# A state-space scan in four token quarters instead of two halves, with the layer norms' last power moved over the stage borders

## What was changed

The state space goes over the tokens in four quarters of 512, and a unit is both channel blocks of one state row, again 1024 elements wide, so that there are again 64 units. Buffers that are read while the next quarter is prepared (u, gate, delta, delta·u, and the projection) exist twice; the decays have two buffers in PSUM; one PSUM bank is left free for the prologue. The prologue of the next quarter is cut into pieces that the engines issue at fixed units of the running quarter, and the gating, output projection and residual of the quarter before are done in the same way. The rows of B are picked out by one f32 matmul in place of two bf16 matmuls over three parts, so that the split falls away; Relu of softplus goes from VectorE to ScalarE, and delta·u of quarters 1 to 3 goes to GpSimd. At the borders between layers, the power of the last group moves behind the border (`last_power`), and only the last group's normalization waits for it. In the attention the bias is added batch by batch on GpSimd, and GpSimd's clearing of buffers waits for the normalization; in the first mixture of experts the final scaling goes to ScalarE and its gain to GpSimd.

```diff
-def normed_group(nc, m, g, normed):
-
+def last_power(nc, m, power):
+
+    tiles = slice((GROUPS - 1) * GT, GROUPS * GT)
+    nc.gpsimd.tensor_tensor(m.rstd[:, tiles], m.ve[:, tiles], m.mhalf[:, tiles], ALU.pow).then_inc(power, 1)
+
+
+def normed_group(nc, dve, m, g, power, normed):
+
+    if g == GROUPS - 1:
+        dve.wait_ge(power, 1)
...
 def state_space(nc, m):
...
-    UNITS, SLOTS, ROWS_AHEAD, B_AHEAD, LEAD = CH * NST, 6, 8, 3, 4
+    QUARTERS, QB, SLOTS, LEAD, LAG, PAIRS = GROUPS, BATCH // GROUPS, 8, 4, 2, NST // 2
+    BY_POOL = [n for n in range(NST) if n % 3 == 2]
+    B_ROW, DECAYS, ACCUMULATED, FREE = 0, 1, 5, 7
+    CONVOLVED_AT, OUT_AT, XD_AT, Z_AT, RES_AT = (0, 2), 3, 5, (7, 8), (10, 12)
+    U_AT, CROW_AT, ABS_AT, LN_AT, GATE_AT = (2, 4), 7, (9, 10), 12, (13, 15)
+    Y_AT, X_AT, DELTA_AT, DU_AT, POWER_AT = 1, 4, 12, 12, 5
...
+        pick = sb("pick_rows", [96, NST, P])
...
+        delta = sb("delta", [P, 2, CH, BANK])
+        t_abs = sb("t_abs", [P, CH, BANK])
+        t_relu = sb("t_relu", [P, CH, BANK])
+        y = sb("y_gated", [P, CH, BANK])
+        du = m.xn[:].rearrange("p (i c a) d -> p i c (a d)", i=2, c=CH)
+        cs = sb("c_rows", [P, NST, BANK])
+        bs = sb("b_rows", [P, len(BY_POOL), BANK])
+        hs = sb("h_state", [P, SLOTS, CH * BANK])
...
+        def decay_banks(unit):
+            return ps[:, DECAYS + 2 * (unit % 2):DECAYS + 2 * (unit % 2) + CH, :]
...
+                for q in range(QUARTERS):
+                    sp.wait_ge(s["ss_crow"], q + 1)
+                    sp.dma_start(bc_dram[q], xd[DTR:96, q % 2, :]).then_inc(s["ss_cput"], 16)
+                    sp.wait_ge(s["ss_cput"], 16 * (q + 1))
+                    for k in range(PAIRS):
+                        if q:
+                            sp.wait_ge(s["ss_hc"], NST * (q - 1) + 2 * k + 2)
+                        sp.dma_start(cs[:, 2 * k:2 * k + 2, :],
+                                     on_all_partitions(bc_dram[q, NST + 2 * k:NST + 2 * k + 2])).then_inc(c_got[k], 16)
+                        for n in (2 * k, 2 * k + 1):
+                            if n in BY_POOL:
+                                j = BY_POOL.index(n)
+                                if q:
+                                    sp.wait_ge(s["ss_dbp"], len(BY_POOL) * (q - 1) + j + 1)
+                                sp.dma_start(bs[:, j, :], on_all_partitions(bc_dram[q, n])).then_inc(b_got[j], 16)
...
+                for unit in range(QUARTERS * NST):
+                    q, n = divmod(unit, NST)
+                    if n % 2 == 0:
+                        pool.wait_ge(c_got[n // 2], 16 * (q + 1))
+                    pool.wait_ge(s["ss_h"], unit + 1)
+                    h = hs[:, unit % SLOTS, :].rearrange("p (c t) -> p c t", c=CH)
+                    nc.gpsimd.tensor_tensor(h, h, cs[:, n:n + 1, :].to_broadcast([P, CH, BANK]), ALU.mult)\
+                        .then_inc(s["ss_hc"], 1)
+                    if n == DU_AT and q + 1 < QUARTERS:
+                        pool.wait_ge(s["ss_delta"], q + 2)
+                        nc.gpsimd.tensor_tensor(du[:, (q + 1) % 2], delta[:, (q + 1) % 2], u[:, (q + 1) % 2], ALU.mult)\
+                            .then_inc(s["ss_du"], 1)
+                    if unit + LEAD < QUARTERS * NST and by_pool(unit + LEAD):
+                        spread_b(unit + LEAD)
+                    if n == POWER_AT and q:
+                        group_power(nc, pool, m, q - 1, s["ss_stats"], s["ss_power"])
...
+                def make_delta(q):
+                    dve.wait_ge(s["ss_ln"], q + 1)
+                    nc.vector.tensor_tensor(delta[:, q % 2], t_relu[:], t_abs[:], ALU.add).then_inc(s["ss_delta"], 1)
+
+                def gated(q):
+                    dve.wait_ge(s["ss_acc"], NST * (q + 1))
+                    nc.vector.tensor_tensor(y[:], states, gate[:, q % 2], ALU.mult).then_inc(s["ss_y"], 1)
+
+                def add_to_residual(q):
+                    dve.wait_ge(s["ss_o"], q + 1)
+                    x = m.x[:, q * GT:(q + 1) * GT, :].rearrange("p t d -> p (t d)")
+                    nc.vector.tensor_tensor(x, x, ps[:, FREE, :], ALU.add).then_inc(s["ss_x"], 1)
+                    residual_stats(nc, dve, m, q, s["ss_stats"], s["ss_x"], q + 1)
...
+                dve.wait_ge(s["ss_gate"], CH)
+                zeros(1)
+                dve.wait_ge(s["ss_abs"], 2 * CH)
+                zeros(0)
+                make_delta(0)
+                dve.wait_ge(s["ss_delta"], 1)
+                nc.vector.tensor_tensor(du[:, 0], delta[:, 0], u[:, 0], ALU.mult).then_inc(s["ss_du"], 1)
+                for unit in range(QUARTERS * NST):
+                    q, n = divmod(unit, NST)
+                    h = hs[:, unit % SLOTS, :]
+                    if by_pool(unit):
+                        dve.wait_ge(s["ss_dbp"], spread(unit) + 1)
+                    else:
+                        dve.wait_ge(s["ss_du"], q + 1)
+                        dve.wait_ge(s["ss_pick"], picked(unit) + 1)
+                        if unit >= SLOTS:
+                            dve.wait_ge(s["ss_acc"], unit - SLOTS + 1)
+                        nc.vector.tensor_tensor(h.rearrange("p (c t) -> p c t", c=CH), b_row, du[:, q % 2], ALU.mult)\
+                            .then_inc(s["ss_dbu"], 1)
+                        dve.wait_ge(s["ss_dbu"], picked(unit) + 1)
+                    dve.wait_ge(s["ss_da"], CH * (unit + 1))
+                    nc.vector.tensor_tensor_scan(h, decay_banks(unit).rearrange("p c t -> p (c t)"), h, 0.0, ALU.mult,
+                                                 ALU.add).then_inc(s["ss_h"], 1)
+                    if q and n == Y_AT:
+                        gated(q - 1)
+                    if q and n == X_AT:
+                        add_to_residual(q - 1)
+                    if q + 1 < QUARTERS and n == DELTA_AT:
+                        make_delta(q + 1)
+                gated(QUARTERS - 1)
+                add_to_residual(QUARTERS - 1)
 
...
             def _(pe):
...
+                def xd_product(q):
+                    pe.wait_ge(s["ss_u"], CH * (q + 1))
                     for c in range(CH):
...
+                        ins = nc.tensor.matmul(ps[0:96, FREE, :], w.x_w[:, c, :], u[:, q % 2, c, :], start=(c == 0),
+                                               stop=(c == CH - 1))
+                    ins.then_inc(s["ss_xd"], 1)
...
+                def pick_row(unit):
+                    q, n = divmod(unit, NST)
+                    pe.wait_ge(s["ss_crow"], q + 1)
+                    nc.tensor.matmul(ps[:, B_ROW, :], pick[DTR:96, n, :], xd[DTR:96, q % 2, :], start=True, stop=True)\
+                        .then_inc(s["ss_pick"], 1)
+
+                def add_state(unit):
+                    pe.wait_ge(s["ss_hc"], unit + 1)
+                    for c in range(CH):
+                        ins = nc.tensor.matmul(ps[:, ACCUMULATED + c, :], m.ident[:],
+                                               hs[:, unit % SLOTS, c * BANK:(c + 1) * BANK], start=False, stop=False,
+                                               skip_group_check=True)
+                    ins.then_inc(s["ss_acc"], 1)
+
+                def out_product(q):
+                    pe.wait_ge(s["ss_y"], q + 1)
+                    for t in range(GT):
                         for c in range(CH):
...
+                            ins = nc.tensor.matmul(ps[:, FREE, t * P:(t + 1) * P], y[:, c, t * P:(t + 1) * P],
+                                                   w.out_w[:, c, :], start=(t == 0 and c == 0), stop=(c == CH - 1),
+                                                   skip_group_check=True)
+                    ins.then_inc(s["ss_o"], 1)
...
+                def next_quarter(q, n):
+                    if n == CONVOLVED_AT[0]:
+                        pe.wait_ge(s["ss_gate"], CH * q)
+                        conv(q, 0, FREE)
+                    if n == CONVOLVED_AT[1]:
+                        pe.wait_ge(s["ss_u"], CH * q + 1)
+                        conv(q, 1, FREE)
+                    if n == XD_AT:
+                        if q > 1:
+                            pe.wait_ge(s["ss_x"], q - 1)
+                        xd_product(q)
+                    if n == Z_AT[0]:
+                        pe.wait_ge(s["ss_crow"], q + 1)
+                        z_product(q, 0, FREE)
+                    if n == Z_AT[1]:
+                        pe.wait_ge(s["ss_abs"], 2 * CH * q + 2)
+                        z_product(q, 1, FREE)
+                    if n == RES_AT[0]:
+                        pe.wait_ge(s["ss_abs"], 2 * CH * (q + 1))
+                        res_product(q, 0, FREE)
+                    if n == RES_AT[1]:
+                        pe.wait_ge(s["ss_gate"], CH * q + 1)
+                        res_product(q, 1, FREE)
...
+                    conv(0, c, ACCUMULATED + c)
+                for c in range(CH):
+                    res_product(0, c, DECAYS + 2 + c)
+                xd_product(0)
```

(140 more changed lines are left out.)

321 lines of the change are left out of this document (74 added, 247 removed).

## What the kernel has to compute

```python
xr = x @ W_in
xs, res = (xr[..., :d_in], xr[..., d_in:])
...
u = jax.nn.silu(xc.transpose(0, 2, 1))          # xc: causal convolution of xs, 4 taps
x_dbl = u @ W_x
delta = jax.nn.softplus(x_dbl[..., :dt_rank] @ W_dt + b_dt)
Bm = x_dbl[..., dt_rank:dt_rank + n]
Cm = x_dbl[..., dt_rank + n:]
A = -jnp.exp(A_log)
deltaA = jnp.exp(delta[..., None] * A)
deltaB_u = delta[..., None] * Bm[:, :, None, :] * u[..., None]
hs = _ssm_scan(deltaA, deltaB_u)                # h = deltaA * h + deltaB_u along the tokens
y = jnp.einsum('bldn,bln->bld', hs, Cm) + u * D
y = y * jax.nn.silu(res)
return y @ W_out
```

## Where the time went without the edit

| | before |
|---|---|
| median of three executions | 1288.92 us (1283.59 to 1290.24) |
| the profiled execution | 1292.3 us, span 1291.0 us |
| PE / PEld busy | 945.5 us (73%) / 574.5 us (44%) |
| DVE / ACT / POOL busy | 771.8 us (60%) / 462.3 us (36%) / 513.8 us (40%) |
| mean granted TensorE clock | 0.884 of full speed |

### Its profile

One profiled execution on the slowest core, in us unless ns is written; L12 is line 12 of the kernel. 1 busy time (PEld: TensorE's weight loads), 2 busy tenths in 40 slices (PEclk: granted clock), 3 DMA queues, 4 the chain that ended last, 5 costly groups with the idle time before them and its releaser, 6 DMA issues. The chain is left out here.

```text
span 1291.0 us, 17616 instructions
## 1 busy us (share of the span) xinstructions
PE 945.5 (73%) x5998; PEld 574.5 (44%) x5998; DVE 771.8 (60%) x1672; ACT 462.3 (36%) x884; POOL 513.8 (40%) x398
## 2 busy tenths in 40 slices
PE   1967797677698487568887894981478889695894
PEld 1322232222355345345554463970345566354782
DVE  4189956999324623676874775427545665577334
ACT  3243324333122221135555771210124445484120
POOL 3159940999304212763500213753611200202672
PEclk9968998898899789679999896995769999899897
DMA  5053004320270000434330301120523330001122
GB/s 212 4 212 114 16 1 146 119 81 1 76 185 2 1 1 1 120 90 123 78 87 2 131 2 47 45 61 11 142 68 92 96 100 3 1 1 34 39 49 74
DMA packets 68414, 85.99 MB, mean 67 GB/s; under 512 B 5504, under 2 KB 57704, under 8 KB 65640
## 3 DMA queue, kind: packets, MB, share of 16 engines
q1 hardware_dynamic: 65384, 78.84, 20.8%
q0 software_dynamic: 2944, 6.04, 1.8%
HBM read 65.30 MB, written 19.14 MB: 65 GB/s over the span
## 5 line engine op out<-in xcount | busy, mean ns | idle before, releaser
L1377 DVE TENSOR_REDUCE at_max<-psum 128x4 f32<-128x1024 f32 (+1 forms) x128 | 147.0, 1162 | 109.5 <-PE psum L1190 109.4
L288 POOL TENSOR_TENSOR ln_rstd<-ln_var_eps,minus_half 128x4 f32<-128x4 f32 x44 | 45.6, 1037 | 340.0 <-DVE ln_var_eps L281 340.0
L490 POOL TENSOR_TENSOR h_state<-h_state,c_rows 128x1024 f32<-128x1024 f32 x64 | 148.9, 2350 | 73.6 <-DVE h_state L560 73.6
L613 PE MATMUL psum<-h_state,ident 128*128 128x512 f32 x256 | 140.6, 684 | 51.1 <-POOL h_state L490 50.9
L1482 ACT ACTIVATE at_e<-psum 128x1024 f32<-128x1024 f32 (+1 forms) x128 | 122.7, 959 | 115.2 <-PE psum L1217 114.6
L560 DVE TENSOR_TENSOR_SCAN h_state<-psum,h_state 128x1024 f32<-128x1024 f32 x64 | 144.4, 2282 | 4.5
L737 ACT ACTIVATE psum<-delta,pack_early 128x1020 f32<-128x1020 f32 x64 | 71.4, 1115 | 132.3 <-DVE h_state L560 130.4
L613 PEld LDWEIGHTS psum<-h_state,ident 128*128 128x128 f32 x256 | 49.7, 209 | 131.3 <-POOL h_state L490 89.3
L1217 PE MATMUL psum<-at_q_stack,at_k_stack 128*128 128x256 bf16 (+1 forms) x512 | 81.6, 271 | 10.6 <-DVE at_max L1377 7.0
L1190 PE MATMUL psum<-at_k_stack,at_q_stack 96*128 96x256 bf16 (+1 forms) x512 | 86.0, 287 | 4.4 <-DMA at_k_stack<-at_k_parts 4.4
L1231 PE MATMUL psum<-at_e,at_v 128*32 128x256 f32 (+1 forms) x1024 | 78.1, 378 | 0.4 <-ACT at_v L1497 0.3
(11 more groups left out here) (313 smaller groups left out, 2031.4 us busy)
## 6 DMA issues: line engine op xcount, KB each, us to landing
c_rows<-bc_rows_scratch SPq DMA_DIRECT2D x32, 512.0 KB, 3.8
at_k_parts<-at_qk_parts SPq DMA_DIRECT2D x48, 192.0 KB, 6.8
at_q_stack<-at_q_parts SPq DMA_DIRECT2D x48, 192.0 KB
at_k_stack<-at_k_parts SPq DMA_DIRECT2D x16, 576.0 KB
toeplitz<-kernel_scratch SPq DMA_DIRECT2D x8, 1024.0 KB, 11.0
b_rows<-bc_rows_scratch SPq DMA_DIRECT2D x10, 512.0 KB, 5.1
e_w<-in_m_w_dram SPq DMA_DIRECT2D x2, 2048.0 KB, 10.5
at_q_parts<-at_qk_parts SPq DMA_DIRECT2D x16, 192.0 KB, 3.9
```

The source lines that it names most:

```text
L490: nc.gpsimd.tensor_tensor(hs[:, unit % SLOTS, :], hs[:, unit % SLOTS, :], cs[:, row % ROWS_AHEAD, :], ALU.mult).then_inc(s["ss_hc"], 1)
L613: ins = nc.tensor.matmul(ps[:, 4 + 2 * c + q, :], m.ident[:], hs[:, unit % SLOTS, q * BANK:(q + 1) * BANK], start=False, stop=False, skip_ ...
L1377: nc.vector.tensor_reduce(mx[:, i, GS * j:GS * j + GS], slot_heads(("sq", s, i))[:, :, 0:key_end[i]], AX.X, ALU.max).then_inc(k["mx"], 1)
```

## Timing with the edit

New time over old: 0.9596, so faster.

| | before | after |
|---|---|---|
| median | 1288.05 us (4 runs, 1283.59 to 1290.24) | 1235.31 us (4 runs, 1233.76 to 1237.25) |
| ratio | | 0.9596, 95% interval 0.9566 to 0.9625 |
| span of the profiled execution | 1291.0 us | 1235.9 us |
| PE / DVE / ACT / POOL busy | 945.5 / 771.8 / 462.3 / 513.8 us | 959.2 / 745.9 / 518.8 / 528.4 us |

The change made the kernel 4.0% faster. First the view of windows after, cut at the first product with B of each quarter: first prologue, quarters 0 to 3, the end of the state space (columns as in the earlier trace rows).

The account below looks back on a forecast made before the run. VectorE and GpSimd were taken to bound the scans. The state space saves 42.6 + 14 + 7 - 21 = 43 us and the borders 6, in all 49 us: 1240 us, between 1222 and 1266, faster with 0.92.

Parts of the forecast that it names:

- What bounds the scans: State space scans: VectorE and GpSimd bound them, busy 97.17 and 95.81 us in the first half's 102.6 us.
- Remaining scans, 208 us: State space: again 64 scans of 2.28 us with the same products, so 102.6 + 105.0 = 208 us remain.
- the middle prologue, minus 42.6 us: State space, between the two halves: the 42.6 us in which nothing is scanned fall away.
- Joins, plus 21 us: Three quarters' joins in the state space: each gives back 5 us of VectorE work and 2 us of ScalarE table stalls.
- The strongest way to the other side: Prologue pieces block TensorE's and ScalarE's queues: 18 us lost per quarter, 72 instead of 21, giving 1297 us; slower had 0.05.
- First prologue, minus 14 us: Ahead of the first units: 34.4 us shrink to an estimated 20 with a quarter of the tokens and no bf16 split.
- end, minus 7 us: Behind the last units of the state space: 16.9 us shrink to about 10 us.
- Borders, minus 6 us: Six borders between layers: each loses about one power of 1.01 us from its chain.
- attention and experts, nil: Layers behind the state space: the changes in attention and experts were taken to gain nothing.

## Review

### Why the prediction was right, and which of its terms were mis-sized

**The main cause.** The kernel became 52.7 us faster (1288.05 to 1235.31 us) mostly because the state space is prepared in quarters beside the scans: put into the kernel before by itself, the new state space took 34.0 us off (1289.70 to 1255.68 us), and in the traces the next layer began 36.4 us earlier (342.75 to 306.33 us). Of these, 19.9 us come from the shorter start, 8.9 from the stretch of the scans with the middle prologue, and 7.7 from the end. That the pieces lie beside the scans is what makes it a gain in this form: with the same pieces issued between the quarters, the kernel took 1315.02 us, more than before the change, with 35.2 us at a join in which nothing is scanned.

**What bounds the scans.** I put the bound on VectorE and GpSimd. That was so before (97.17 and 95.81 us busy in 102.60). In the second quarter, which carries a prologue, it moved in part to TensorE, busy for 60.22 of 64.39 us, with VectorE at 55.14 and GpSimd at 54.18. In the trace TensorE does its work in the order in which the program issues it: at the first join the convolution of a later quarter, 3.70 us, runs ahead of the adds of a unit that GpSimd had finished 3.0 us before they began. VectorE waited 4.23 us for each of the first two gatings, and 0.80 us for the third, at which no convolution stood in the queue. The prediction also overlooked that the change itself gives TensorE more to do: the 44 matmuls that pick the rows of B take 50.7 us in f32, and took 16.0 us in bf16, and VectorE waited 12.4 us for them (4.6 before). What that costs by itself no run shows.

**Remaining scans, 208 us, and the middle prologue, minus 42.6 us.** Right in kind: 64 scans of 2284 ns after, 2282 ns before, and the stretch of 42.60 us without scans is gone.

**Joins, plus 21 us: the term that was too small.** From the first product with B to the end of the last scan it took 241.3 us; 207.6 us are what the two halves' scans took before, so the joins gave back 33.7 us. I had counted 5 us of VectorE's work and 2 us of waits for ScalarE's tables at each of three joins. The work was nearly right: VectorE was busy for 214.1 us in place of 197.3 in the scans, 16.8 us more where 15 were forecast. The waits were the miss: its idle time rose from 10.3 to 27.2 us, 16.9 us more where 6 were forecast. Of the waits after, 21.7 us ended with TensorE (12.4 ahead of the products with B, 9.3 ahead of the gating). With three of four taps left out of the later quarters' convolutions, 17.0 us less for TensorE, the scans became 13.2 us shorter, and VectorE's waits 12.7 of them. The tables were nearly no cost: 34 loads of 1283 ns, and scans waited 1.1 us for ScalarE. The strongest way to the other side, named in the prediction, was pieces that block TensorE's and ScalarE's queues, at 18 us in every quarter. TensorE's part of it acts, at a smaller size, and on VectorE's products and gatings, not on the decays or on GpSimd: the three quarters that carry a prologue were 6.9, 12.5 and 12.7 us longer than a quarter of the 207.6 us.

**First prologue, minus 14 us, and end, minus 7 us: too small and right.** The start became 19.9 us shorter (units from 54.5 us instead of 74.4). The convolution and the gate's matmuls, now for half as many tokens, end 9.8 us earlier: they begin 2.8 us earlier, without VectorE's copies of weights for the split ahead of them, and take 11.8 us in place of 18.9. From there to the first step of softplus it is 7.3 us less, where the split stood (ScalarE's copy of the rows waited 5.16 us for it, and softplus came behind that copy) beside projections of half the tokens; the rest up to the units is 2.8 us less. So the split can account for 10.1 us at most (2.8 and 7.3); no run separates it from the fewer tokens. The end became 7.7 us shorter, border included (18.15 to 10.48 us).

**Borders, minus 6 us, and attention and experts, nil: too small.** The traces show 18.7 us behind the state space. At five borders VectorE's wait fell from 1.44 us to 0.33, and at a sixth from 1.73 to 0.32, near the 1.01 us that I had taken for each. Not counted: the border behind the first experts' layer, where 4.1 us pass on GpSimd between its last operation and the next layer's first, so that taking one power off its end shortened VectorE's wait from 5.22 to 1.43 us; and the normalization ahead of the attention, 6.86 us before and 4.19 after, because GpSimd's clearing of buffers no longer runs beside it. With attention and the experts' end put back the kernel took 1240.81 us, 5.5 us more than with all of the change; the step from the state space alone to that kernel is 14.9 us. Of these, 7.0 us are the six borders (5 × 1.11 + 1.41, the state space's own among them) and 3.8 the experts'. The remaining 4 us aren't settled. In the layers behind the state space TensorE ran the same matmuls in both kernels, but was busy for 715.3 us in the first and 711.0 us in the second, about the same difference; that it comes from the edits, or lies on the path, isn't shown. Between two kernels with the same attention its length differed as much (196.6 and 201.0 us), and TensorE's busy time in it by 4.0 us.

The rewritten end of the experts' layer bought almost nothing: from the normalization of the batch attention to that of the second attention it took 181.31 us with it and 182.16 without, as the border waited for GpSimd; VectorE stood there for 4.39 us with it and 1.43 us without.

That the sum came out close (49 us forecast, 52.7 measured) is in part luck, because its errors went both ways. In the two profiled executions, which lie 55.1 us apart, the joins were 12.7 us dearer, the start 5.9 us better, the end 0.7 us better, and the layers behind 12.7 us better (18.7 against 6).

### What to carry to other kernels

Work moved beside a bound stage costs what it holds up on the engines that it shares with that stage, not only its own length: look up what of the running stage's work will stand behind each piece, here the last adds behind a convolution. Add up the work of the engine that had room, too: here the change of the picks from bf16 to f32 gave TensorE 34.7 us more. A prologue in pieces that isn't hidden costs its whole chain at every join (35.2 us here, at three joins, where one prologue of 42.6 us stood before), so such a cut pays only with the overlap. Ahead of a border, see which engine's end it follows; shortening another's end turns into a wait.

### What the runs showed of the hardware

VectorE's sum of two SBUF tensors of 128x1024 f32 took 1.23 us while GpSimd was idle (first quarter, and at every join with the prologue between the scans) and 2.65 to 2.66 us while GpSimd multiplied in SBUF; its product of a PSUM and an SBUF tensor of the same size took 1.19 to 1.23 us in the scans, where GpSimd multiplied nearly all the time. Here is the same line in the kernel with the change:

```profile
51.99 1.23 DVE L520 TENSOR_TENSOR delta<-t_relu,t_abs 128x1024 f32<-128x1024 f32 x1 [4.63 <-ACT t_abs L704]
...
100.24 2.65 DVE L520 TENSOR_TENSOR delta<-t_relu,t_abs 128x1024 f32<-128x1024 f32 x1
```

The normalization of 16 tiles took 6.93 us beside GpSimd's clearing and 4.19 us without. The Trainium skill, "GPSIMD Engine Reference", section 1 (Specifications), says that GpSimd's SBUF interfaces are shared with VectorE, with contention for VectorE instructions in a 2-port mode or with two SBUF inputs. The sum of two SBUF tensors agrees; in which mode the normalization, with one SBUF tensor, ran is not in its rows.

A change of ScalarE's table cost 1.29 to 1.30 us from the start of the load to the start of the next activation, in 30 of the 34 loads of the state space; in the other four the activation waited longer, for TensorE. The Trainium skill, "ScalarE: Activation LUTs", section "What ACT_TABLE_LOAD costs", gives about 1283 ns for the load, which the rows show, and some 1380 ns of drain for every switch to another set, which they don't: in this timeline of ScalarE at a join the load starts when the Silu ends and the decay 1.29 us after that.

```profile
119.88 0.69 ACT L676 ACTIVATE u<-psum,pack_early 128x512 f32<-128x512 f32 x1 [0.36 <-PE psum L568]
120.59 1.28 ACT L715 ACT_TABLE_LOAD   x1
121.88 1.30 ACT L715 ACTIVATE psum<-delta,pack_early 128x510 f32<-128x510 f32 x2
```
